# A language-model layer on one core: split input stored by token tile, and layer norm's scaling on ScalarE

## The chip, the cores and the metric

One core of a Trainium2 chip runs the whole program. The metric is device time in microseconds (us), the median of several executions. Engines are TensorE (PE; its weight loads are PEld), VectorE (DVE), ScalarE (ACT), GpSimd (POOL) and SyncE (SP), which here only issues DMAs; SPq rows are its DMA issues.

## What is computed

Eight sequences of 512 tokens pass through an embedding with a low-rank correction, one Mamba block and one gated expert block, each block behind a layer norm. The reference, cut to what matters here:

```python
h = orig_W[ids] + where(mask, delta_table[idx], 0)         # embedding, (8, 512, 1024)

def _layernorm(x, axis=-1, eps=1e-05):
    m = jnp.mean(x, axis=axis, keepdims=True)
    v = jnp.var(x, axis=axis, keepdims=True)
    return (x - m) / jnp.sqrt(v + eps)

proj = _layernorm(h) @ W_in.T                              # (1024 -> 4096)
u, gate = jnp.split(proj, 2, axis=-1)
u = silu(causal_conv4(u) + conv_b)
dt, Bm, Cm = rmsnorm of the three parts of u @ Wx.T
delta = softplus(dt @ Wdt.T + dt_bias)
state = exp(delta * A) * state + (delta * u) * Bm          # scan over 512 tokens
y = (state . Cm + u * D) * silu(gate)
h = h + y @ W_out.T
h = h + expert_block(_layernorm(h))
```

## The kernel before, in words

The program has four stages, one after the other, with a barrier between them. Only the first two are touched.

**Embedding stage** (`embed_phase`, 32 tiles of 128 tokens, all engines in one software pipeline; `run_tiles` calls `tile(b, t)` four times for each of 8 batches). For tile v: DVE writes the row numbers (`find_row`) and the hit mask (`mask`); POOL gathers 128 rows of 4 KB (`base`); PE multiplies the mask with the correction table (`correct`, L205); DVE adds both (`token`: `h0`, L294), takes statistics (L297) and joins them to mean and variance (`mv`, L300); ACT takes the square root (`deviation`: `std`, L236); DVE inverts it and writes the normalized tile (`norm`: `rstd` L305, `xln` L307); PE turns it in 8 blocks (`turn`: `p_tr`, L212); ACT copies the turned tile from PSUM as the high part (`xhl[.., 0]`, the `scalar.copy` of L243) and DVE subtracts it to get the low part (`xhl[.., 1]`, L321). SP stores `h0` (L158) and the pair of parts, 1 MB a tile (L164). Every engine's queue is fixed by its own `tile` function. In loop step t DVE does `find_row(t+4)`, `mask(t+3)`, `token(t+2)`, `norm(t+1)`, then waits for the high part of tile t and writes its low part; ACT does `deviation(t+2)` and the high part of t; PE does `correct(t+3)` and `turn(t+1)`. `h0`, `xln`, `xhl` and `p_tr` have two buffers each.

**Mamba stage** (`mamba_phase`). The split input of one batch lies on chip as `xln` (128 partitions, 2 parts, 8 blocks of 128 features, 512 tokens), 32 KB a partition. `in_mm` (L718) multiplies it with two-part weights: for one of 16 channel groups 24 matmuls make u and 24 the gate, each with 512 moving columns. A load of one half (4 of the 8 feature blocks, 2 MB) is one DMA (`load_xln`, L507). At the stage's start PE does the projections of batch 0 alone (16 channel groups), then both batches' work is interleaved: while the scan of one batch runs (POOL forms `db`, ACT `da`, DVE scans at L1037 and multiplies with C at L1047, PE sums over states in `p_y` L736), PE makes the projections of the next batch. In the last but one pair of a batch SP waits for the first half of the last gate product (`gh_mm`) and for its end (`g_mm`), and loads the two halves for the batch after next. The next step's u product (L718) waits for the first half at its start and for the second half after 12 of its 24 matmuls, and the scan's sums of that step stand behind it in PE's queue. In the turn between the batch-0 projections and the first scan, SP also has the loads of small parameters, the store of B and C (`store_bc`) and their broadcast loads behind these two.

Of the kernel before, what the change touches and what calls it, by code (L numbers as in the profile page):

```python
# [80 lines left out]
def embed_phase(nc, io, scr):  # L81
    with ExitStack() as ctx:
# [26 lines left out]
        rstd = m.sb("rstd", [P, 2, 1])  # L109
        eps = m.sb("eps", [P, 1])  # L110
# [21 lines left out]
        rstd_ok = m.sem("rstd_ok")  # L132
        xln_ok = m.sem("xln_ok")
# [10 lines left out]
        def _(sp):  # L144
# [15 lines left out]
            def tile(b, t, more):  # L160
                if more(t + 2):
                    store_h0(b, t + 2)
                sp.wait_ge(lo_ok, TT * b + t + 1)
                sp.dma_start(one(scr["xln"], b).rearrange("p e k (t n) -> p e k t n", t=TT)[:, :, :, t]  # L164
                             .rearrange("p e k n -> p (e k) n"),
                             xhl[:, t % 2].bitcast(F32).rearrange("p e (k n) -> p (e k) n", k=KH)
                             ).then_inc(x_st[t % 2], 16)
# [59 lines left out]
        def _(act):  # L227
# [9 lines left out]

            def tile(b, t, more):
                if more(t + 2):
                    deviation(b, t + 2)  # L240
                act.wait_ge(tr_mm, TT * b + t + 1)
                act.wait_ge(x_st[t % 2], 32 * b + 16 * (t // 2) + 16)
                nc.scalar.copy(xhl[:, t % 2, 0], p_tr[t % 2][:, :]).then_inc(hi_ok, 1)  # L243

            for v in range(2):
                deviation(0, v)
            run_tiles(act, tile)

        @block.vector
        def _(dve):  # L250
# [51 lines left out]
            def norm(b, v):  # L302
# [4 lines left out]
                dve.tensor_scalar(xln[:, s], h0[:, s], mv[:, s, 0:1], rstd[:, s, 0:1],  # L307
                                  ALU.subtract, ALU.mult).then_inc(xln_ok, 1)
# [34 lines left out]
def mamba_phase(nc, io, scr):  # L343
# [9 lines left out]
    with ExitStack() as ctx:  # L353
# [5 lines left out]
        xln = m.sb("xln", [P, 2, KH, L], F32R)  # L359
# [123 lines left out]
        def _(sp):  # L483
# [21 lines left out]
            def load_xln(b, half):  # L505
                at = slice(KH // 2 * half, KH // 2 * (half + 1))
                sp.dma_start(xln[:, :, at, :].bitcast(F32), one(scr["xln"], b)[:, :, at, :]).then_inc(xln_ld[half], 16)  # L507
# [203 lines left out]
        def _(pe):  # L711
            def in_mm(s, part, ks, ok, bank=p_in, x_b=None):
                for k in ks:
                    if x_b is not None and k == KH // 2:
                        pe.wait_ge(xln_ld[1], 16 * (x_b + 1))
                    at = (2 * k + part) * P
                    for n_, (a, c) in enumerate(((0, 0), (1, 0), (0, 1))):
                        mm = pe.matmul(bank[:], w[:, s, a, at:at + P], xln[:, c, k, :],  # L718
# [72 lines left out]
            def step(s, ps, pi, b, nxt=False, close=False, last_x=False, norm=False, ahead=False, split=False):  # L791
                def inputs_ready(x_b):
                    pe.wait_ge(w_ld[s], 48 * (pi - PAIRS + 1))
                    pe.wait_ge(xln_ld[0], 16 * (x_b + 1))
                    pe.wait_ge(gn_ok, 2 * pi + s + 1)

                if ps is None:
# [3 lines left out]
                    else:  # L801
                        pe.wait_ge(wlo_ok, 2 * t + 2)
                        pe.wait_ge(xln_ld[0], 16)
# [816 lines left out]
def build(nc, io, out):  # L1620
    scr = {
        "h0": nc.dram_tensor("h0_scratch", (BATCH * TT, P, H), F32).ap(),
        "xln": nc.dram_tensor("xln_scratch", (BATCH, P, 2, KH, L), F32).ap(),
# [31 lines left out]
```

## Time and profile before

| what | value |
|---|---|
| median of 3 runs | 5243.32 us (5243.01 to 5250.71) |
| the profiled execution, its own time | 5242.57 us |
| its span | 5241.0 us |
| PE, DVE, POOL, ACT busy | 89%, 79%, 61%, 49% of the span |
| mean granted TensorE clock | 0.951 of full speed |
| embedding stage | 0 to 223 us |
| projections of batch 0 alone | 239 to 434 us |
| scans | 446 to about 3900 us |
| the last two stages | after that, to 5241 us |

A timeline row reads: start, busy time, engine, source line, operation, output tile <- input tiles, shape of both, how many were merged; in brackets the engine's idle time before it and what ended that. A row that merges several has the time from the first start to the last end. The rows used are in a section of their own below.

### The profile page before, as it was taken

To read this page: it belongs to the slowest core of one execution; us is meant where nothing else is said; L and a number is where in the kernel's file an instruction comes from. 1 tells how busy PE (TensorE), PEld (TensorE's weight loads), DVE (VectorE), ACT (ScalarE), POOL (GpSimd) and SP (SyncE) were. 2 spreads that over 40 slices of the span, in tenths; PEclk is the share of its full clock that TensorE was granted. 3 is DMA by queue.
4 is the path that set the end of the run, shared out by engine and by line. 5 is a ranking of instruction groups with operands and counts; after the bars stand their busy time and mean duration, and the time that the engine had idled before them with its cause. 6 is when DMAs were issued, how large, how long until landed. Compare 5 with 4: busy or idle time off the path is not lost. (4 is left out here: it accounts for less than half of the span.)

```text
span 5241.0 us, 71652 instructions
## 1 busy us (share of the span) xinstructions
PE 4642.7 (89%) x22420; PEld 3511.5 (67%) x22420; DVE 4117.9 (79%) x3307; ACT 2592.1 (49%) x4598; POOL 3188.8 (61%) x1444
## 2 busy tenths in 40 slices
PE   8798999999899899999989989975554999998999
PEld 4476766666666666667667767764443888886777
DVE  7634999999999899999989989999995333334444
ACT  1243666666666566666656666665553111112221
POOL 1003998899899899889989989999992000000000
PEclk9998999999999999999999999996667999999999
DMA  9986335434433533443453353322004555542111
GB/s 289 347 319 268 132 131 190 176 132 166 177 135 135 205 135 135 166 178 133 166 192 129 133 222 135 134 89 76 23 23 129 144 144 145 145 127 94 69 67 64
DMA packets 435429, 785.56 MB, mean 150 GB/s; under 512 B 56849, under 2 KB 272817, under 8 KB 396098
## 3 DMA queue, kind: packets, MB, share of 16 engines
q1 hardware_dynamic: 426114, 750.60, 41.8%
q0 software_dynamic: 4608, 16.78, 1.0%
q10 hardware_dynamic: 4608, 16.78, 0.8%
q8 instruction: 72, 1.18, 0.1%
q14 instruction: 27, 0.22, 0.0%
HBM read 564.36 MB, written 219.69 MB: 150 GB/s over the span
## 5 line engine op out<-in xcount | busy, mean ns | idle before, releaser
L670 POOL TENSOR_TENSOR ssm_db<-ssm_du,ssm_b_all 128x1024 f32<-128x1024 f32 x1024 | 2405.5, 2380 | 92.6 <-DVE ssm_da L1037 39.2
L1037 DVE TENSOR_TENSOR_SCAN ssm_da<-ssm_da,ssm_db 128x1024 f32<-128x1024 f32 x768 | 1753.4, 2283 | 20.7 <-POOL ssm_db L670 12.3
L718 PE MATMUL ssm_p_in<-ssm_xln,ssm_w 128*128 128x512 f32 x5712 | 1457.0, 408 | 108.0 <-issue 32.3
L718 PEld LDWEIGHTS ssm_p_in<-ssm_xln,ssm_w 128*128 128x128 f32 x5712 | 1071.1, 192 | 387.2 <-issue 79.9
L870 ACT ACTIVATE ssm_da<-ssm_delta,ssm_par 128x511 f32<-128x511 f32 x2048 | 1327.6, 680 | 0.0
L736 PE MATMUL ssm_p_y<-ssm_ident,ssm_h 128*128 128x128 f32 x8192 | 1091.5, 285 | 184.8 <-POOL ssm_h L677 144.7
L736 PEld LDWEIGHTS ssm_p_y<-ssm_ident,ssm_h 128*128 128x128 f32 x8192 | 981.0, 148 | 359.6 <-POOL ssm_h L677 199.2
L1047 DVE TENSOR_TENSOR ssm_h<-ssm_da,ssm_c_all 128x1024 f32<-128x1024 f32 x768 | 940.1, 1224 | 86.7 <-PE ssm_p_y L736 46.0
L1199 PE MATMUL out_p_o<-out_wo_hl,out_y_hl 128*128 128x512 f32 x3072 | 705.0, 391 | 48.4 <-DVE out_wo_hl L1270 38.4
L677 POOL TENSOR_TENSOR ssm_h<-ssm_h,ssm_c_all 128x1024 f32<-128x1024 f32 x256 | 605.8, 2366 | 232.8 <-DVE ssm_h L1037 232.8
L1199 PEld LDWEIGHTS out_p_o<-out_wo_hl,out_y_hl 128*128 128x128 f32 x3072 | 578.3, 189 | 175.0 <-issue 32.0
L868 ACT COPY ssm_da<-ssm_reset 128x2 f32<-128x2 f32 x1024 | 167.5, 164 | 949.0 <-DVE ssm_h L1047 807.9
L1037 DVE TENSOR_TENSOR_SCAN ssm_h<-ssm_da,ssm_db 128x1024 f32<-128x1024 f32 x256 | 583.3, 2279 | 0.0
L775 PE MATMUL ssm_p_in<-ssm_u_raw,ssm_taps 128*128 128x512 f32 x880 | 413.7, 613 | 5.3 <-ACT ssm_u_raw L897 3.3
L684 POOL TENSOR_TENSOR ssm_du<-ssm_delta,ssm_u 128x512 f32<-128x512 f32 x128 | 163.3, 1276 | 294.5 <-DVE ssm_delta L1053 294.5
L1257 DVE TENSOR_TENSOR out_h<-out_h,out_p_o 128x1024 f32<-128x1024 f32 x32 | 39.1, 1221 | 357.9 <-PE out_p_o L1199 357.9
L1209 ACT ACTIVATE out_g<-out_g 128x2048 f32<-128x2048 f32 x32 | 61.3, 1917 | 461.8 <-DVE out_h L1257 450.3
L775 PEld LDWEIGHTS ssm_p_in<-ssm_u_raw,ssm_taps 128*128 128x128 f32 x880 | 161.3, 193 | 189.1 <-issue 163.5
L760 PE MATMUL ssm_p_dt<-ssm_dt_hl,ssm_wdt 65*128 65x512 f32 x384 | 135.0, 464 | 153.1 <-issue 110.4
L760 PEld LDWEIGHTS ssm_p_dt<-ssm_dt_hl,ssm_wdt 65*128 65x128 f32 x384 | 70.6, 210 | 208.7 <-issue 201.0
L1401 PE MATMUL ffn_p_z<-ffn_wz_hl,ffn_x_hl 128*128 128x512 f32 x768 | 196.2, 404 | 0.4 <-DVE ffn_x_hl L1507 0.4
L909 ACT COPY ssm_yt<-ssm_p_y 128x512 f32<-128x512 f32 x128 | 74.8, 585 | 237.0 <-PE ssm_p_y L736 237.0
(135 smaller groups left out, 3535.8 us busy)
## 6 DMA issues: line engine op xcount, KB each, us to landing
ssm_w<-w_scratch SPq DMA_DIRECT2D x112, 2048.0 KB, 8.2
xln_scratch<-emb_xhl SPq DMA_DIRECT2D x32, 1024.0 KB, 8.7
ssm_xln<-xln_scratch SPq DMA_DIRECT2D x16, 2048.0 KB, 10.3
w_scratch<-ssm_w SPq DMA_DIRECT2D x16, 2048.0 KB
u_scratch<-ssm_u_new SPq DMA_DIRECT2D x128, 256.0 KB, 3.3
g_scratch<-ssm_g_new SPq DMA_DIRECT2D x128, 256.0 KB, 3.6
ssm_u<-u_scratch SPq DMA_DIRECT2D x128, 256.0 KB, 3.0
ssm_b_all<-bc_scratch SPq DMA_DIRECT2D x64, 512.0 KB, 9.7
```

The lines of the kernel that those rows point to most:

```text
L670: pool.tensor_tensor(db[:, j % DR], du[:, s:s + 1, :].to_broadcast([P, G, L]), b_all[:, G * j:G * j + G, :], ALU.mult).then_inc(db_ok, 1)
L677: pool.tensor_tensor(h[:, j % HR], h[:, j % HR], c_all[:, G * j:G * j + G, :], ALU.mult).then_inc(hc_pool, 1)
L718: mm = pe.matmul(bank[:], w[:, s, a, at:at + P], xln[:, c, k, :], start=(k == 0 and n_ == 0), stop=(k == KH - 1 and n_ == 2))
L736: mm = pe.matmul(p_y[:, at], h[:, j % HR, n_, at], ident[:], is_transpose=True, start=(j == 0 and n_ == 0 and t == 0), stop=(j == NG - 1 a ...
L760: mm = pe.matmul(p_dt[:], wdt[:, s, a, :], dt_hl[:, c, :], start=(n_ == 0), stop=(n_ == 2))
L775: mm = pe.matmul(p_in[:], taps[:, s, k, :], u_raw[:, TAPS - 1 - k:TAPS - 1 - k + L], start=(k == 0), stop=(k == TAPS - 1))
L868: nc.scalar.copy(da[:, j % 2, :, 0:1], reset[:])
L870: a = nc.scalar.activation(da[:, j % 2, n_, 1:L], delta[:, s, 1:L], ACT.Exp, scale=par[:, s, G * j + n_:G * j + n_ + 1])
L1037: dve.tensor_tensor_scan(at.rearrange("p n l -> p (n l)"), da[:, j % 2].rearrange("p n l -> p (n l)"), db[:, j % DR].rearrange("p n l -> p ...
L1047: dve.tensor_tensor(h[:, j % HR], da[:, j % 2], c_all[:, G * j:G * j + G, :], ALU.mult).then_inc(hc_ok, 1)
L1199: mm = pe.matmul(p_o[s][:, 512 * c:512 * c + 512], ys[s][:, a, k, :], wo_hl[:, e, k, 512 * c:512 * c + 512], start=(k == 0 and n_ == 0), s ...
L1401: mm = pe.matmul(p_z[:], x_hl[:, a, k, :], wz_hl[:, e, k, :], start=(k == 0 and n_ == 0), stop=(k == KH - 1 and n_ == 2))
```

## The change

Three things change. First, ACT does layer norm's scaling in the embedding stage: DVE makes a per-token shift (minus mean times inverse deviation) in a small instruction, and ACT writes `xln` as `h0 * rstd + shift`. Second, the scratch tensor in memory is laid out by token tile, so a tile's store writes one piece of 8 KB a partition where it wrote 16 of 512 bytes. Third, the copy on chip in the Mamba stage is laid out by token tile as well: a half is loaded by four DMAs of 512 KB in pieces of 2 KB (before: one of 2 MB in pieces of 8 KB), and each of `in_mm`'s matmuls reads its 512 moving columns as four runs of 128, 8 KB apart.

```diff
@@ SP, embedding
-                sp.dma_start(one(scr["xln"], b).rearrange("p e k (t n) -> p e k t n", t=TT)[:, :, :, t]
-                             .rearrange("p e k n -> p (e k) n"),
-                             xhl[:, t % 2].bitcast(F32).rearrange("p e (k n) -> p (e k) n", k=KH)
-                             ).then_inc(x_st[t % 2], 16)
+                sp.dma_start(one(scr["xln"], TT * b + t).rearrange("p e k n -> p (e k n)"),
+                             xhl[:, t % 2].bitcast(F32).rearrange("p e h -> p (e h)")).then_inc(x_st[t % 2], 16)
@@ ACT, embedding
+            def norm(b, v):
+                s, i = v % 2, TT * b + v
+                act.wait_ge(shift_ok, i + 1)
+                nc.scalar.activation(xln[:, s], h0[:, s], ACT.Identity, scale=rstd[:, s, 0:1],
+                                     bias=shift[:, s, 0:1]).then_inc(xln_ok, 1)
+
             def tile(b, t, more):
                 if more(t + 2):
                     deviation(b, t + 2)
+                if more(t + 1):
+                    norm(b, t + 1)
                 act.wait_ge(tr_mm, TT * b + t + 1)
                 act.wait_ge(x_st[t % 2], 32 * b + 16 * (t // 2) + 16)
                 nc.scalar.copy(xhl[:, t % 2, 0], p_tr[t % 2][:, :]).then_inc(hi_ok, 1)
...
+            norm(0, 0)
             run_tiles(act, tile)
@@ DVE, embedding
-                dve.tensor_scalar(xln[:, s], h0[:, s], mv[:, s, 0:1], rstd[:, s, 0:1],
-                                  ALU.subtract, ALU.mult).then_inc(xln_ok, 1)
+                dve.tensor_scalar(shift[:, s], mv[:, s, 0:1], rstd[:, s, 0:1], -1.0,
+                                  ALU.mult, ALU.mult).then_inc(shift_ok, 1)
@@ Mamba stage
-        xln = m.sb("xln", [P, 2, KH, L], F32R)
+        xln = m.sb("xln", [P, TT, 2, KH, P], F32R)
@@ SP
-                sp.dma_start(xln[:, :, at, :].bitcast(F32), one(scr["xln"], b)[:, :, at, :]).then_inc(xln_ld[half], 16)
+                for t in range(TT):
+                    sp.dma_start(xln[:, t, :, at].bitcast(F32), one(scr["xln"], TT * b + t)[:, :, at]
+                                 ).then_inc(xln_ld[half], 16)
@@ PE
-                        pe.wait_ge(xln_ld[1], 16 * (x_b + 1))
+                        pe.wait_ge(xln_ld[1], 16 * TT * (x_b + 1))
...
-                        mm = pe.matmul(bank[:], w[:, s, a, at:at + P], xln[:, c, k, :],
+                        mm = pe.matmul(bank[:].rearrange("p (t n) -> p t n", t=TT), w[:, s, a, at:at + P],
+                                       xln[:, :, c, k, :],
                                        start=(k == 0 and n_ == 0), stop=(k == KH - 1 and n_ == 2))
```

The other waits for `xln_ld` count 16 * TT for each batch in the same way.

How the instructions stand in ACT's queue in one step of the embedding loop, before (an even t; REGISTER_ALU and ISA rows handle loop counters and waits; a number after L is the source line of that version):

```order
L236 ACTIVATE emb_std<-emb_mv,emb_eps 128x1 [waits emb_mv_ok]
L242 REGISTER_ALU [waits emb_tr_mm]
L243 CAST emb_xhl<-emb_p_tr 128x1024 [waits emb_x_st0]
L235 REGISTER_ALU
L236 ACTIVATE emb_std<-emb_mv,emb_eps 128x1 [waits emb_mv_ok]
```

And the same place of ACT's queue in the changed kernel:

```order
L236 ACTIVATE emb_std<-emb_mv,emb_eps 128x1 [waits emb_mv_ok]
L241 ACTIVATE emb_xln<-emb_h,emb_shift,emb_rstd 128x1024 [waits emb_shift_ok]
L250 REGISTER_ALU [waits emb_tr_mm]
L251 CAST emb_xhl<-emb_p_tr 128x1024 [waits emb_x_st0]
L235 REGISTER_ALU
L236 ACTIVATE emb_std<-emb_mv,emb_eps 128x1 [waits emb_mv_ok]
```

The 128x1024 activation of tile t+1 stands between the root of tile t+2 and the high part of tile t; no table load stands in the loop in either version.

DVE's queue in one step of the same loop, before:

```order
L297 BN_STATS emb_stat<-emb_h 128x6
L298 ISA
L300 BN_AGGR emb_mv<-emb_stat 128x2 [waits emb_stats_ok]
L305 RECIPROCAL emb_rstd<-emb_std 128x1 [waits emb_std_ok]
L307 TENSOR_SCALAR emb_xln<-emb_h,emb_mv,emb_rstd 128x1024 [waits emb_rstd_ok]
L321 TENSOR_TENSOR emb_xhl<-emb_p_tr,emb_xhl 128x1024 [waits emb_hi_ok]
```

And DVE's queue at that place in the changed kernel:

```order
L306 BN_STATS emb_stat<-emb_h 128x6
L307 ISA
L309 BN_AGGR emb_mv<-emb_stat 128x2 [waits emb_stats_ok]
L314 RECIPROCAL emb_rstd<-emb_std 128x1 [waits emb_std_ok]
L316 TENSOR_SCALAR emb_shift<-emb_mv,emb_rstd 128x1 [waits emb_rstd_ok]
L330 TENSOR_TENSOR emb_xhl<-emb_p_tr,emb_xhl 128x1024 [waits emb_hi_ok]
```

The 128x1024 instruction between the reciprocal and the low part has become one of 128x1; the low part still waits for the high part (`emb_hi_ok`).

SP's queue in the turn from the batch-0 projections to the first scan, before:

```order
L507 DMA ssm_xln<-xln_scratch 128x2x2048 [waits ssm_gh_mm]
L507 DMA ssm_xln<-xln_scratch 128x2x2048 [waits ssm_g_mm]
L529 DMA u_scratch<-ssm_u_new 128x512 [waits ssm_un_ok]
L531 DMA g_scratch<-ssm_g_new 128x512 [waits ssm_gn_ok]
L493 DMA ssm_par<-in_par 128x17
L494 DMA ssm_wdt<-w_scratch 65x2x128
L517 DMA ssm_u<-u_scratch 128x512 [waits ssm_u_st1]
L547 DMA bc_scratch<-ssm_xn 32x512 [waits ssm_xn_ok]
```

And there in the changed kernel:

```order
L517 DMA ssm_xln<-xln_scratch 128x2x512 [waits ssm_gh_mm]
L517 DMA ssm_xln<-xln_scratch 128x2x512 x3
L517 DMA ssm_xln<-xln_scratch 128x2x512 [waits ssm_g_mm]
L517 DMA ssm_xln<-xln_scratch 128x2x512 x3
L540 DMA u_scratch<-ssm_u_new 128x512 [waits ssm_un_ok]
L542 DMA g_scratch<-ssm_g_new 128x512 [waits ssm_gn_ok]
```

Six more issues stand ahead of the five DMAs that lead to the store of B and C.

## Rows read from the trace of the kernel before

**Rows 1.** Windows: length, busy us of PE, PEld, DVE, ACT, POOL, clock, DMA share, GB/s.

```profile
50.00:200.00 150.00, 144.09 (x302) 68.66 (x301) 131.52 (x251) 29.86 (x50) 22.86 (x25) 1.00 1.07 351
250.00:430.00 180.00, 180.00 (x748) 139.66 (x747) 68.25 (x74) 77.41 (x100) 0.00 (x0) 1.00 0.86 312
500.00:3500.00 3000.00, 2776.02 (x14214) 2064.51 (x14212) 2888.86 (x1768) 1953.55 (x3642) 2706.95 (x1206) 0.98 0.43 153
```

**Rows 2.** Timeline of one tile of the embedding stage.

```profile
105.67 0.21 DVE L300 BATCH_NORM_AGGREGATE emb_mv<-emb_stat 128x2 f32<-128x12 f32 x1 [0.15 <-DVE emb_stat L297]
105.79 0.11 DVE L305 RECIPROCAL emb_rstd<-emb_std 128x1 f32<-128x1 f32 x1
105.91 0.29 ACT L236 ACTIVATE emb_std<-emb_mv,emb_eps 128x1 f32<-128x1 f32 x1 [4.86 <-DVE emb_mv L300]
105.94 0.81 DVE L307 TENSOR_SCALAR emb_xln<-emb_h,emb_mv,emb_rstd 128x1024 f32<-128x1024 f32 x1
106.11 0.99 ACT L243 CAST emb_xhl<-emb_p_tr 128x1024 fp32r<-128x1024 f32 x1
106.81 1.97 PE L212 MATMUL emb_p_tr<-emb_ident,emb_xln 128*128 128x128 f32 x8 [0.16 <-DVE emb_xln L307]
107.14 1.22 DVE L321 TENSOR_TENSOR emb_xhl<-emb_p_tr,emb_xhl 128x1024 fp32r<-128x1024 f32 x1 [0.39 <-ACT emb_xhl L243]
108.92 3.78 PE L205 MATMUL emb_p_tab<-emb_table,emb_hit 64*128 64x512 f32 x4
...
111.65 0.21 DVE L300 BATCH_NORM_AGGREGATE emb_mv<-emb_stat 128x2 f32<-128x12 f32 x1 [0.15 <-DVE emb_stat L297]
```

**Rows 3.** Waits from 20 to 215 us: total us, times, longest us.

```profile
DVE emb_xhl L321 <- ACT emb_xhl L243: 12.9, 31, 1.3
...
ACT emb_xhl L243 <- DMA xln_scratch<-emb_xhl: 2.4, 1, 2.4
```

**Rows 4.** ACT groups by line: count, then busy us, mean ns, idle before.

```profile
L890 ACT ACTIVATE ssm_conv<-ssm_p_in,ssm_wx 128x512 f32<-128x512 f32 x12 | 9.3, 778 | 32.5 <-PE ssm_p_in L718 32.5
...
L909 ACT COPY ssm_yt<-ssm_p_y 128x512 f32<-128x512 f32 x121 | 70.8, 585 | 209.9 <-PE ssm_p_y L736 209.9
...
L931 ACT ACTIVATE ssm_u_new<-ssm_conv 128x512 f32<-128x512 f32 x13 | 8.2, 632 | 21.9 <-DVE ssm_conv L1026 21.9
```

**Rows 5.** Timeline of the embedding stage's end.

```profile
206.34 0.21 DVE L300 BATCH_NORM_AGGREGATE emb_mv<-emb_stat 128x2 f32<-128x12 f32 x1 [0.15 <-DVE emb_stat L297]
...
215.06 1.01 ACT L243 CAST emb_xhl<-emb_p_tr 128x1024 fp32r<-128x1024 f32 x1 [3.86 <-DMA xln_scratch<-emb_xhl]
...
223.14 0.35 SPq L485 DMA_DIRECT2D ssm_ident<-in_ident  x1
```

**Rows 6.** SP's DMA queue q1, 100 to 200 us, then 226 to 245 us.

```profile
q1 hardware_dynamic: 36972, 26.07, 81.0%
```

```profile
q1 hardware_dynamic: 928, 7.31, 99.3%
```

**Rows 7.** Timeline of the Mamba stage's start.

```profile
238.66 5.47 PE L718 MATMUL ssm_p_in<-ssm_xln,ssm_w 128*128 128x512 f32 x12 [11.22 <-DMA ssm_xln<-xln_scratch]
```

**Rows 8.** Timeline of the turn to the first scan.

```profile
431.26 3.35 SPq L507 DMA_DIRECT2D ssm_xln<-xln_scratch  x2
...
437.24 0.52 SPq L517 DMA_DIRECT2D ssm_u<-u_scratch  x1
...
439.84 0.35 SPq L547 DMA_DIRECT2D bc_scratch<-ssm_xn  x1
...
448.42 0.33 SPq L566 DMA_DIRECT2D ssm_b_all<-bc_scratch  x1
```

**Rows 9.** Timeline where a new batch's input arrives during the scan.

```profile
1727.92 4.22 SPq L507 DMA_DIRECT2D ssm_xln<-xln_scratch  x2
...
1741.93 4.62 PE L718 MATMUL ssm_p_in<-ssm_xln,ssm_w 128*128 128x512 f32 x12 [1.84 <-DMA ssm_xln<-xln_scratch]
...
1748.25 1.23 DVE L1047 TENSOR_TENSOR ssm_h<-ssm_da,ssm_c_all 128x1024 f32<-128x1024 f32 x1 [1.97 <-PE ssm_p_y L736]
```

More of the change, by code:

```diff
@@ L109, in embed_phase @@
         rstd = m.sb("rstd", [P, 2, 1])
+        shift = m.sb("shift", [P, 2, 1])
         eps = m.sb("eps", [P, 1])
@@ L132, in embed_phase @@
         rstd_ok = m.sem("rstd_ok")
+        shift_ok = m.sem("shift_ok")
         xln_ok = m.sem("xln_ok")
@@ L793, in inputs_ready @@
                     pe.wait_ge(w_ld[s], 48 * (pi - PAIRS + 1))
-                    pe.wait_ge(xln_ld[0], 16 * (x_b + 1))
+                    pe.wait_ge(xln_ld[0], 16 * TT * (x_b + 1))
                     pe.wait_ge(gn_ok, 2 * pi + s + 1)
@@ L802, in step @@
                         pe.wait_ge(wlo_ok, 2 * t + 2)
-                        pe.wait_ge(xln_ld[0], 16)
+                        pe.wait_ge(xln_ld[0], 16 * TT)
                     pe.wait_ge(tap_ok, TAPS * (t + 1))
@@ L1622, in build @@
         "h0": nc.dram_tensor("h0_scratch", (BATCH * TT, P, H), F32).ap(),
-        "xln": nc.dram_tensor("xln_scratch", (BATCH, P, 2, KH, L), F32).ap(),
+        "xln": nc.dram_tensor("xln_scratch", (BATCH * TT, P, 2, KH, P), F32).ap(),
         "w": nc.dram_tensor("w_scratch", (DT, P, 2, WU + P), F32).ap(),
```

## Prediction

> **What bounds the kernel now.** I read four views, in this order. The windows tell which engine limits which stage [rows 1]: in the embedding stage PE is busy 144 of 150 us and DVE 131.5, and the DMA share is at its limit, so three resources look like the bound. In the projections of batch 0 PE is busy all of 180 us. In the scans DVE is busy 2889 of 3000 us and PE 2776, so DVE is the bound and PE has little to spare. The timeline of one embedding tile then tells which of the three sets the pace there [rows 2]. From one statistics join to the next is 111.65 - 105.67 = 5.98 us. The loop that closes over this is: DVE joins the statistics (ends 105.88), ACT takes the root (105.91), ACT copies the high part (106.11 to 107.10), DVE starts the low part (107.14) and goes on without a gap worth naming to the next join. DVE writes `xln` (105.94 to 106.75) inside ACT's time, and still idles 0.39 us before the low part; the view of waits has this 31 times, 12.9 us in all [rows 3]. So DVE's queue with a piece of ACT in it sets the pace. The store is no bound: ACT waited for it once, 2.4 us [rows 3]. PE is just behind: 3.78 us of `correct` and 1.97 us of `turn` are 5.75 of the 5.98 us [rows 2]. The last views are the timelines at the three kinds of places where the split input is loaded [rows 7 to 9].
>
> **The scaling on ACT.** In the changed queue the 128x1024 activation of tile t+1 stands between the root of t+2 and the high part of t. The root of t+2 waits for DVE's join in this same step, and DVE's low part of t waits for the high part. So the new instruction lies inside the loop, between the two ends that DVE waits across; what it replaces on DVE was hidden in that wait. Its length is not in the trace. The nearest row is the activation with a scale and a bias for each partition on 512 columns, 778 ns [rows 4]. The other 512 columns cost 990 ns (the copy of 1024 columns [rows 2]) less 585 (the copy of 512 [rows 4]), about 408 with the unrounded 993. The input comes from SBUF and not PSUM: 632 against 585 ns [rows 4] adds 47. Sum 1.23 us. ACT starts its next instruction before the last one's end: the root takes 0.29 us, the copy begins 0.20 after it [rows 2], so 0.09 overlap, and the loop grows by 1.14 us. The lower bound leaves out what the two operands add: 632 + 408 - 90 = 0.95 us. The upper one adds 0.05 us for the shift coming later than the root has passed: `xln` began at 105.94, so a small shift instruction of about the reciprocal's 0.11 us ends at 106.05 and ACT could begin at about 106.1, where the copy began; I take 0.
>
> The step is then 5.98 + 1.14 = 7.12 us. PE gets `xln` at 106.11 + 1.23 = 107.34, 0.5 us later than its 106.81, with 5.75 us of work in 7.12: it is not the bound. DVE ends the shift at about 106.05 and starts the low part at 107.14 + 1.14 = 108.28: its wait grows from 0.39 to 2.2 us. POOL's gathers and both stores keep pace with a slower loop. Nothing else covers the 1.14 us. There are 32 tiles; the join of tile 2 is the first in the loop and that of tile 31 the last, so 29 intervals: 29 x 1.14 = **+33.1 us**, between 27.6 and 34.5.
>
> **The stage's end.** From the last join (206.34 + 0.21 = 206.55) to the next stage's first instruction at 223.14 are 16.6 us [rows 5]. The chain now goes through the last three stores: the high part of tile 31 waited 3.86 us for the store of tile 29. In the changed kernel: high part of 29 late by 1.14, its low part done 3.6 us after the join, the store of 1 MB in 8 KB pieces about 5 us, high and low part of tile 31 2.2 us, the last store another 5, 0.2 to the barrier: 16.0 us. That is **-0.6 us**; from -3 (both stores at 4 us) to +0.5.
>
> **The loads in smaller pieces.** Two rows of the DMA queue give the cost of a piece [rows 6]. In the embedding stage 36972 packets took 81.0% of 16 engines in 100 us: 35.1 ns each, of 705 bytes in the mean. At the next stage's start 928 packets took 99.3% of 16 engines in 19 us: 325 ns each, of 7.9 KB. The line through both rises by (325 - 35.1) / (7.88 - 0.705) = 40.4 ns a KB, so 35.1 - 28.5 = 6.6 ns are left at zero bytes. One piece of 8 KB becomes four: 3 x 6.6 = 20 ns on 325. A batch's 4 MB are 512 pieces of 8 KB, 32 on each engine: 32 x 20 ns = 0.6 us. Bounds: 0, and 1.2 us where the cost is twice that. A gain is possible only if four small DMAs start flowing sooner than a large one; that is a rival.
>
> Where it falls on the path: (a) the start: PE's first matmuls wait 11.22 us for the first half [rows 7], the projections of batch 0 leave PE no gap [rows 1], so +0.6. (b) The turn to the first scan: the store of B and C is issued at 439.84 and the broadcasts that wait for it at 448.42, 8.6 us for a small store behind 4 MB of input [rows 8]: +0.6. SP's six further issues cost 6 x 0.65 = 3.9 us, but the first half's issues lie in SP's wait for the gate product (the second half went out at 431.26 + 3.35 - 0.6 = 434.0), so 3 x 0.65 = 1.95 us count. SP was free at 437.76 and issued the store at 439.84: 2.08 us of cover for 1.95, so nothing; without that cover all 1.95. (c) Six times in the scan: PE waits 1.84 us for the second half, and its 12 matmuls then take 4.62 us against 180/748 x 12 = 2.9 at full clock [rows 1, 9]; DVE then idles 1.97 us for PE's sums [rows 9]. PE late is DVE late here, so 6 x 0.6 = +3.6. Together **+4.8 us**, between 0 and 9.6, and up to 3 more where the two places that kept the full clock lose it too.
>
> What the Trainium skill would make of this: its page "DMA: Bandwidth & Descriptors", section "Specifications", gives 512 B as the smallest transfer at line rate. By that, 2 KB pieces cost nothing against 8 KB ones, the 4.8 us are 0 and the sum below would be 32.5 us. The rows speak against it as far as they go: the queue that mostly moved 512 B pieces had 705 B in 35.1 ns, 20 GB/s an engine, and the one with 7.9 KB pieces 24.
>
> **Matmuls that read four runs.** No row has a moving operand in several runs. The nearest one-run rows give 240 ns a matmul of 512 columns [rows 1]; the three jumps are long contiguous runs apart, and I take 0. Upper bound: four matmuls of 128 columns instead. `turn` makes 8 of these in 1.97 us [rows 2], but in another number format with several passes, so it says only that a jump is not free for certain. A rival takes it.
>
> **The sum.** 33.1 - 0.6 + 4.8 = 37.3 us. On the profiled execution's own time, 5242.57 + 37.3 = 5279.9; the median of the runs shown is 0.75 above that execution, so **5280.6 us**. Its own range: 5243.3 + 27.6 - 3 + 0 = 5268 to 5243.3 + 34.5 + 0.5 + 9.6 + 3 = 5291. A measurement of this kernel can tell about 0.2%, 10.5 us, from no change.
>
> **Rivals.**
>
> 1. *The store in 512-byte pieces held the embedding loop, and the activation finds room* (faster). The DMA share is 1.07 in the windows [rows 1]. With 8 KB pieces the 1 MB costs each engine 8 x 325 ns = 2.6 us where it cost at most 128 x 35 = 4.5; PE's 5.75 us would be the next bound. The loop gains 0.23 x 29 = 6.7 us, the end at most the 3.86 + 2.4 us of waits: 5243.3 - 13 = 5230. It decides only if ACT's high part waits for the store and not for the root in most steps; the one wait of 2.4 us speaks against it, and the queue order too. Chance 0.03.
>
> 2. *The scaling is partly covered*: the shift and the activation of t+1 do not wait for the join of this step, so an activation that starts early would be free. For it: both inputs of tile t+1 exist before. Against: ACT's queue is in order and the root of t+2 stands ahead. If it held, only the loads and the end are left: 5243.3 - 0.6 + 4.8 = 5247.5, no change. Chance 0.04.
>
> 3. *Four small loads land sooner than one large one.* From the first issue to PE's start on the second half are 14.0 us [rows 9], and the transfer itself needs 32 x 325 ns = 10.4; the rest is latency and issue, and quarters may shorten it. The wait of 1.84 us could go, and DVE's with it: about 10 us less over six places instead of 3.6 more, 5280.6 - 13.6 = 5267. Against: both halves were in the queue before the first had landed, so most of that latency lies beside transfer already. Chance 0.08.
>
> 4. *Jumps slow the matmuls.* At 20 ns each, a batch's projections alone on PE grow by 16 x 48 x 20 ns = 15 us plus two more groups, 2; in the scan PE has 48 x 20 ns = 1 us more in a step with 7% to spare of 27 us, so perhaps a third shows, 110 x 0.3 = 33: 5332. Chance 0.04.
>
> 5. *PE's clock falls in the embedding loop*, since PE now idles in it: its two idle stretches share 7.12 - 5.75 = 1.4 us a tile. After 1.84 us idle the clock was at its lower level, 1.2 GHz [rows 9]. At half speed PE's 5.75 us are 11.5 and bound the loop, which makes PE busy and the clock return; if a fifth of the tiles ran so, 6 x 4.4 = 26: 5308. Chance 0.05.
>
> **How the numbers follow.** Forecast 0.76, rivals 0.03, 0.04, 0.08, 0.04, 0.05. Its own range holds most of the forecast and borders on rival 3; the range is 5267 to 5294, three us wider above for a brief loss of clock in the embedding loop. Faster by over 0.2% (below 5232.8): rival 1, 0.03. Within: rival 2 and its neighbourhood, 0.05. Slower: the rest, 0.92.
>
> **What would show it.** Right: a period of about 7.1 us between the joins (L309) in the embedding stage; the activation L241 at 1.2 us, ACT's wait before the high part gone and DVE's before the low part at about 2.2 us; the Mamba stage's first instruction near 256; the first scan's wait for its input and PE's waits for `xln` each up to a us longer; matmuls of L729 at the same 240 ns. Wrong: a period near 6 us (rival 2), one near 5.8 (rival 1), shorter waits for `xln` (3), more than 180 us for 748 matmuls (4), a clock under 1.00 in the embedding windows (5).

## The result, and the profile after

The changed kernel takes 5281.2 us (median of 4 runs, 5279.8 to 5282.3) against 5245.0 for the kernel before (four runs, measured alongside): ratio 1.007, 95% interval 1.0055 to 1.0085. It is slower by about 36 us. The forecast was 5280.6 us, 5267 to 5294. The profiled execution has a span of 5279.9 us against 5241.0, 38.9 more. Where they lie:

| stretch | before | after | difference | forecast |
|---|---|---|---|---|
| 29 steps of the embedding loop (joins of tiles 2 to 31) | 172.75 | 208.15 | +35.4 | +33.1 |
| from the last join to the Mamba stage | 16.59 | 14.29 | -2.3 | -0.6 |
| Mamba stage to the first output addition | 3829.7 | 3835.2 | +5.5 | +4.8 |
| the rest | 1188.2 | 1188.5 | +0.3 | 0 |

(The tile 2 join, from which the first row counts, came at 33.54 us and before at 33.59.)

One tile of the embedding stage in the changed kernel, from its timeline; it answers to [rows 2]:

```profile
105.90 0.21 DVE L309 BATCH_NORM_AGGREGATE emb_mv<-emb_stat 128x2 f32<-128x12 f32 x1 [0.15 <-DVE emb_stat L306]
106.02 0.11 DVE L314 RECIPROCAL emb_rstd<-emb_std 128x1 f32<-128x1 f32 x1
106.14 0.29 ACT L236 ACTIVATE emb_std<-emb_mv,emb_eps 128x1 f32<-128x1 f32 x1 [4.83 <-DVE emb_mv L309]
106.17 0.21 DVE L316 TENSOR_SCALAR emb_shift<-emb_mv,emb_rstd 128x1 f32<-128x1 f32 x1
106.42 1.24 ACT L241 ACTIVATE emb_xln<-emb_h,emb_shift,emb_rstd 128x1024 f32<-128x1024 f32 x1
107.56 0.99 ACT L251 CAST emb_xhl<-emb_p_tr 128x1024 fp32r<-128x1024 f32 x1
...
108.59 1.23 DVE L330 TENSOR_TENSOR emb_xhl<-emb_p_tr,emb_xhl 128x1024 fp32r<-128x1024 f32 x1 [2.21 <-ACT emb_xhl L251]
```

Read down the starts: root 106.14, activation 106.42, high part 107.56, low part 108.59. Before, the high part began 0.20 us after the root; now it begins 1.42 after it. DVE's idle time before the low part is 2.21 us where it was 0.39. Its wait in total went from 12.9 us in 31 times [rows 3] to this:

```profile
DVE emb_xhl L330 <- ACT emb_xhl L251: 68.3, 31, 2.2
```

The window that answers to the first of [rows 1] (length, busy us of PE, PEld, DVE, ACT, POOL, clock, DMA share, GB/s):

```profile
50.00:200.00 150.00, 120.14 (x252) 57.41 (x252) 97.48 (x210) 49.57 (x64) 19.67 (x21) 1.00 0.80 292
```

PE, DVE and the DMA engines are all less busy than before, in the same 150 us: nothing is at its limit, and the stage is slower. The bound is a chain through two engines. PE is 80% busy and its granted clock stays at 1.00.

The stage's end, from the timeline; it answers to [rows 5]:

```profile
249.55 1.01 ACT L251 CAST emb_xhl<-emb_p_tr 128x1024 fp32r<-128x1024 f32 x1 [1.45 <-DMA xln_scratch<-emb_xhl]
250.59 1.23 DVE L330 TENSOR_TENSOR emb_xhl<-emb_p_tr,emb_xhl 128x1024 fp32r<-128x1024 f32 x1 [1.24 <-ACT emb_xhl L251]
256.19 0.35 SPq L494 DMA_DIRECT2D ssm_ident<-in_ident  x1
```

The wait for the store of two tiles ago is 1.45 us and was 3.86. From the last low part's end, 251.82, to the next stage are 4.4 us.

Two of the places where a new batch's input arrives during the scan, the first and the third of six, from the timelines of SP and PE; the last rows answer to [rows 9]:

```profile
884.26 6.97 SPq L517 DMA_DIRECT2D ssm_xln<-xln_scratch  x8
...
900.78 4.60 PE L729 MATMUL ssm_p_in<-ssm_xln,ssm_w 128*128 128x512 f32 x12 [3.12 <-DMA ssm_xln<-xln_scratch]
```

```profile
1767.39 6.63 SPq L517 DMA_DIRECT2D ssm_xln<-xln_scratch  x8
...
1777.43 4.62 PE L729 MATMUL ssm_p_in<-ssm_xln,ssm_w 128*128 128x512 f32 x12 [1.89 <-DMA ssm_xln<-xln_scratch]
...
1783.41 3.07 PE L729 MATMUL ssm_p_in<-ssm_xln,ssm_w 128*128 128x512 f32 x12 [1.36 <-DMA ssm_xln<-xln_scratch]
```

From SP's first issue to PE's start on the second half are 16.5 and 16.0 us, where they were 14.0. What that costs differs: the first place ends 4.1 us later than before (from SP's issue to DVE's `ssm_xn`, 38.5 us against 34.4), the second 2.2, the other four between 0.6 sooner and 0.5 later. The clock explains the difference, below.

### The profile page after: what moved, and what is told of

It is laid out like the page before. It is cut to its first block and busy times, and to the rows that moved or that the text cites. A ratio compares the mean times of both kernels' runs of the same rounds, so it can differ in the third digit from the quotient of the medians.

```text
span 5279.9 us, 71804 instructions
## 1 busy us (share of the span) xinstructions
PE 4648.7 (88%) x22420; PEld 3513.3 (67%) x22420; DVE 4099.4 (78%) x3307; ACT 2630.9 (50%) x4630; POOL 3188.7 (60%) x1444
## 5 line engine op out<-in xcount | busy, mean ns | idle before, releaser
L729 PE MATMUL ssm_p_in<-ssm_xln,ssm_w 128*128 128x512 f32 x5712 | 1460.1, 409 | 112.4 <-DMA ssm_xln<-xln_scratch 33.6
L729 PEld LDWEIGHTS ssm_p_in<-ssm_xln,ssm_w 128*128 128x128 f32 x5712 | 1072.7, 193 | 393.2 <-issue 86.8
```

The lines of the kernel that those rows point to most:

```text
L729: mm = pe.matmul(bank[:].rearrange("p (t n) -> p t n", t=TT), w[:, s, a, at:at + P], xln[:, :, c, k, :], start=(k == 0 and n_ == 0), stop= ...
```

## Experiments

Eleven kernels. Each was run beside the kernel before; times are medians.

### Which of the changes costs the time

**Only the layouts.** The scaling goes back to VectorE, all else as changed.

```diff
-                dve.tensor_scalar(shift[:, s], mv[:, s, 0:1], rstd[:, s, 0:1], -1.0,
-                                  ALU.mult, ALU.mult).then_inc(shift_ok, 1)
+                dve.tensor_scalar(xln[:, s], h0[:, s], mv[:, s, 0:1], rstd[:, s, 0:1],
+                                  ALU.subtract, ALU.mult).then_inc(xln_ok, 1)
```

> The changed kernel with layer norm's scaling back on VectorE; both layout changes stay. Theory (the activation inside the loop between root and high part is nearly the whole loss): the embedding joins are 5.98 us apart as before, the stage ends near 220 us (before: 223.1, changed: 256.2), and only the Mamba stage's loss stays, 38.9 - 33.0 = 5.9 us: in all 5245.0 - 3 + 6 = 5248 us. Rival (the store's new pieces or the layout slow the embedding loop): joins further apart than 6.2 us and a time above 5255.

Measured: 5244.3 us, ratio 0.9998 (0.9989 to 1.0008). Joins 5.958 us apart, Mamba stage from 219.74, and 3834.6 us from there to the first output addition. The embedding stage gains 3.4 us by the larger pieces of the store, all in its end; the Mamba stage loses 4.9 against the one profile of before. All four profiles with the changed kernel's loads have 3831.9 to 3835.2 us there, 3833.9 in the mean, and the three with the old loads 3826.0 to 3830.6, 3828.8 in the mean: 5.1 us.

**Only the scaling.** The kernel before with `norm` on ScalarE as in the change, layouts and DMAs untouched.

> The kernel before with the scaling moved to ScalarE and nothing else; memory layout, loads and matmul operands as before. Theory: joins 7.2 us apart, first instruction of the Mamba stage near 258.5 us (223.1 + 29 x 1.22), nothing further is lost: 5280 us. Rival (the loss needs the new layout too): below 5265.

Measured: 5278.9 us, ratio 1.0068 (1.0051 to 1.0085); joins 7.176 us apart, Mamba stage from 257.81. The two parts are separate, and the scaling is the whole of what can be seen in the total time.

### Is it the work or its place

**High part before the scaling.** The changed kernel with two statements of ScalarE's step swapped.

```diff
             def tile(b, t, more):
                 if more(t + 2):
                     deviation(b, t + 2)
-                if more(t + 1):
-                    norm(b, t + 1)
                 act.wait_ge(tr_mm, TT * b + t + 1)
...
                 nc.scalar.copy(xhl[:, t % 2, 0], p_tr[t % 2][:, :]).then_inc(hi_ok, 1)
+                if more(t + 1):
+                    norm(b, t + 1)
```

> The changed kernel with two rows swapped in ScalarE's step: root of t+2, then the high part of t, then the activation of t+1. Same work on the same engines. Theory (it is the place in the queue, not the work): VectorE's wait before the low part falls back from 2.2 to about 0.4 us, joins 5.9 to 6.1 us apart, 5281.2 - 34 = 5247 us. Rival (1.2 us more of ScalarE per tile cost their time wherever they stand, or the turn that comes later becomes the bound): joins above 6.8 us, 5270 us or more.

Measured: 5246.0 us, ratio 1.0004 (0.9995 to 1.0014); joins 5.960 us apart. From its timeline:

```profile
106.08 0.29 ACT L236 ACTIVATE emb_std<-emb_mv,emb_eps 128x1 f32<-128x1 f32 x1 [3.72 <-DVE emb_mv L309]
...
106.28 0.99 ACT L249 CAST emb_xhl<-emb_p_tr 128x1024 fp32r<-128x1024 f32 x1
107.17 1.24 ACT L241 ACTIVATE emb_xln<-emb_h,emb_shift,emb_rstd 128x1024 f32<-128x1024 f32 x1
107.31 1.22 DVE L330 TENSOR_TENSOR emb_xhl<-emb_p_tr,emb_xhl 128x1024 fp32r<-128x1024 f32 x1 [0.99 <-ACT emb_xhl L249]
```

The same activation of 1.24 us now runs beside the low part. The wait before the low part is 0.99 us, not the 0.4 that was expected: 0.39 plus what DVE no longer has to do between join and low part (0.81 less the shift's 0.21). The expectation forgot that; the loop closes at the same place and the extra wait is free. The work cost nothing that can be measured, its place cost 35 us.

**High part first.** ScalarE's step as high part of t, root of t+2, scaling of t+1.

```diff
             def tile(b, t, more):
-                if more(t + 2):
-                    deviation(b, t + 2)
-                if more(t + 1):
-                    norm(b, t + 1)
                 act.wait_ge(tr_mm, TT * b + t + 1)
...
                 nc.scalar.copy(xhl[:, t % 2, 0], p_tr[t % 2][:, :]).then_inc(hi_ok, 1)
+                if more(t + 2):
+                    deviation(b, t + 2)
+                if more(t + 1):
+                    norm(b, t + 1)
```

> The changed kernel with ScalarE's step as high part of t, root of t+2, activation of t+1, so that the low part of t no longer waits for this step's statistics. Theory: VectorE has about 5.0 us of work in a step and no longer waits for ScalarE; TensorE's 5.75 us become the bound, joins 5.8 to 5.9 us apart; against the version with root, high part, activation 3 to 5 us less: 5243 us. Rival (VectorE is the bound at any order): no difference to that version.

Measured: 5234.9 us, ratio 0.9983 (0.9973 to 0.9993), faster than the kernel before. Joins 5.613 us apart, lower than the 5.8 expected. The window of this kernel, columns as above:

```profile
50.00:190.00 140.00, 140.00 (x300) 68.12 (x300) 113.67 (x250) 63.21 (x75) 22.48 (x24) 1.00 0.99 373
```

PE has no gap left, so this is its pace. The 5.75 us that I had added up for it, 3.78 and 1.97, were merged rows whose ends overlap the next row's start; the real sum is 5.61. With the high part out of the way of the statistics, the DVE loop of 5.96 us is gone, and the scaling on ScalarE leaves DVE at 81% busy. No run has the high part first with the scaling still on VectorE. An estimate from [rows 1], 131.52 us busy in 150 at 5.96 us a tile, gives DVE 5.2 us of work a tile, which would fit into 5.61 too. So the runs show that the order and the move together gain here, not that the gain needs the move.

**High part first, old layouts.** The same order in the kernel before, with its 512-byte stores.

> The kernel before with the scaling on ScalarE in the order high part, root, activation; layouts, stores of 512-byte pieces and loads as before. Two theories. (A) The 512-byte store is no bound even at the faster pace: embedding joins 5.61 us apart as with 8 KB stores, 5245 - 9.5 = 5235 us or a little less. (B) With 512-byte pieces the queues move at most about 350 GB/s (the rate that the kernel before showed at a share of 1.07), and 2.1 MB a tile need 5.9 us: joins 5.9 us apart, ScalarE waiting for the store of two tiles ago, 5244 us.

Measured: 5234.0 us, ratio 0.9976 (0.9965 to 0.9986); joins 5.613 us apart. That is theory (A). Its window and its largest wait for a store (total us, times, longest):

```profile
50.00:190.00 140.00, 140.00 (x301) 68.16 (x300) 115.28 (x250) 59.75 (x75) 22.48 (x24) 1.00 1.09 377
```

```profile
ACT emb_xhl L249 <- DMA xln_scratch<-emb_xhl: 67.7, 21, 3.8
```

The DMA engines moved 377 GB/s with 512-byte pieces, more than the 351 that the kernel before showed at a share of 1.07. A share above 1 was no limit: those 351 were what the loop asked for, and the forecast's reading of the share as "at its limit" was wrong. The 512-byte pieces do cost the DMA engines time: the share is 1.09 for 377 GB/s here and 0.99 for 373 with 8 KB pieces, and at the pace of before 1.07 for 351 against 0.96 for 350 with only the layouts changed. ScalarE waits for the store in two tiles of three, but ends before PE needs it. So the larger pieces of the store buy nothing in the loop, at this pace either; they buy 1 to 3.5 us at the stage's end (14.4 us against 15.4 in this pair, 13.05 against 16.59 with the scaling on VectorE).

### What the loads lose

All of these were read by one number, the time from SP's first issue to PE's start on the second half, at the six places in the scans. Here they stand together.

The last column is the rate of the DMA engines from 2 to 10 us after that first issue.

| kernel | layout | DMAs a half | piece | time, us | GB/s |
|---|---|---|---|---|---|
| before | old | 1 | 8 KB | 14.0 to 14.4 | 402 to 410 |
| two loads, 8 KB | old | 2 | 8 KB | 13.5 to 13.8 | 417 to 423 |
| four loads, 4 KB | old | 4 | 4 KB | 13.7 to 14.5 | 396 to 416 |
| four loads, 2 KB | old | 4 | 2 KB | 15.4 to 16.5 | 321 to 331 |
| half-major | token tile | 1 | 4 KB | 14.1 to 14.9 | 399 to 404 |
| two loads, 2 KB | token tile | 2 | 2 KB | 14.5 to 14.8 | 390 to 396 |
| half-major, four loads | token tile | 4 | 4 KB | 14.9 to 15.6 | 319 to 338 |
| changed | token tile | 4 | 2 KB | 15.3 to 16.5 | 295 to 338 |

The kernels of the first part agree: 13.9 to 14.5 us in the two with the loads of before, 15.1 to 17.0 in the three with those of the changed kernel.

**Four loads in the old layout.**

```diff
-                sp.dma_start(xln[:, :, at, :].bitcast(F32), one(scr["xln"], b)[:, :, at, :]).then_inc(xln_ld[half], 16)
+                for k in range(KH // 2 * half, KH // 2 * (half + 1)):
+                    sp.dma_start(xln[:, :, k, :].bitcast(F32), one(scr["xln"], b)[:, :, k, :]
+                                 ).then_inc(xln_ld[half], 16)
```

> The kernel before, with each half of a batch's input loaded by four DMAs of one feature block (512 KB, pieces of 2 KB); both layouts, the stores and the matmul operands as before. Theory (the loads lose by their smaller pieces, whatever the layout): in the scans PE starts on the second half about 16 us after SP's first issue (before: 14.0, changed: 16.0 to 16.5), the queue moves 330 to 350 GB/s during the load (before 380 over the same stretch), whole time 5 us above the kernel before: 5250 us. Rival (the layout by token tile is to blame, in memory or in the matmuls' reading): 14.0 us, 380 GB/s and 5245 us.

Measured: 5249.3 us, ratio 1.0008 (0.9998 to 1.0017, so the total alone does not settle it), 3836.3 us from the Mamba stage's start to the first output addition against 3829.7. The old layout loses as much as the new one. The same 8 us of the load, 2.1 to 10.1 us after SP's first issue, in the profiles of the kernel before and of this one (columns as above):

```profile
1730.00:1738.00 8.00, 6.78 (x44) 5.36 (x43) 7.93 (x6) 4.08 (x11) 7.07 (x4) 1.00 0.98 407
```

```profile
1736.60:1744.60 8.00, 5.82 (x40) 4.52 (x38) 7.93 (x6) 4.08 (x11) 7.07 (x4) 1.00 1.00 331
```

The DMA engines are as busy and move a fifth less. The rival, that the layout is to blame, is out as the only cause.

**Two loads of 2 KB pieces.**

```diff
-                for t in range(TT):
-                    sp.dma_start(xln[:, t, :, at].bitcast(F32), one(scr["xln"], TT * b + t)[:, :, at]
-                                 ).then_inc(xln_ld[half], 16)
+                for e in range(2):
+                    src = scr["xln"][bass.ds(TT * b, TT)][:, :, e, at].rearrange("t p k n -> p t (k n)")
+                    sp.dma_start(xln[:, :, e, at].bitcast(F32).rearrange("p t k n -> p t (k n)"),
+                                 src).then_inc(xln_ld[half], 16)
```

> The changed kernel with two DMAs of 1 MB for a half (one for each part, all four token tiles) in place of four of 512 KB; the pieces stay at 2 KB. Theory (size of the pieces): second half still about 16 us after the first issue, 330 to 350 GB/s. Rival (number of DMAs, SP's issues of 0.57 us each): the second half's issues end 1.2 us after its first and the wait falls by 1 us or more, to 15 us or less.

Measured: one execution of 5282.0 us; 14.5 to 14.8 us, so the rival's number. Pieces of 2 KB in two DMAs cost 0.2 to 0.7 us against the kernel before, near the forecast's price of 0.6, but 1.0 us in the mean against two DMAs of 8 KB pieces (next experiment). Yet the Mamba stage is no shorter than in the changed kernel (3835.6 us): an earlier landing did not become an earlier end. The trace shows what took the gain. PE waited longer between the two halves than in the changed kernel, and in five of the six places its second 12 matmuls ran wholly or in part at the lower clock, 4.4 to 5.5 us where full clock takes 3.07. In the second place the mean granted clock over them was 0.50, 1.2 GHz all the way:

```profile
1339.33 5.49 PE L730 MATMUL ssm_p_in<-ssm_xln,ssm_w 128*128 128x512 f32 x12 [3.53 <-DMA ssm_xln<-xln_scratch]
```

**Two loads of 8 KB pieces, four of 4 KB pieces**, both in the old layout:

```diff
+                for e in range(2):
+                    sp.dma_start(xln[:, e, at, :].bitcast(F32), one(scr["xln"], b)[:, e, at, :]
+                                 ).then_inc(xln_ld[half], 16)
```

```diff
+                for e in range(2):
+                    for k in range(KH // 2 * half, KH // 2 * (half + 1), 2):
+                        sp.dma_start(xln[:, e, k:k + 2, :].bitcast(F32), one(scr["xln"], b)[:, e, k:k + 2, :]
+                                     ).then_inc(xln_ld[half], 16)
```

> The kernel before with each half loaded by two DMAs of 1 MB (one for each part), pieces of 8 KB as before. Known so far, time from SP's first issue to PE's start on the second half in the scans: one DMA of 8 KB pieces 14.0 us, one of 4 KB pieces 14.4, two of 2 KB pieces 14.7, four of 2 KB pieces 15.4 to 16.5. If the size of the pieces sets this, 14.0 us here; if the number of DMAs does, 14.6 us or more.

> The kernel before with each half loaded by four DMAs of 512 KB in pieces of 4 KB (one part, two feature blocks each). If the size of the pieces sets the landing, 14.4 us from SP's first issue to PE's start on the second half, as with one DMA of 4 KB pieces; if the number of DMAs does, 15.3 us or more, as with four of 2 KB pieces.

Measured, one execution each: 5243.4 and 5248.7 us, beside 5248.3 for one of the kernel before; 13.5 to 13.8 and 13.7 to 14.5 us. Neither expectation was met, both kernels land sooner in the mean than either theory said, 13.6 and 14.0 us. Two or four DMAs alone cost nothing; two of 8 KB pieces even gain 0.4 us. Each theory that has one cause fails: not the number (four of 4 KB are fast), not the size (two of 2 KB are nearly fast).

**Half-major layout**, within a token tile first half, then second half of the features, one DMA with 4 KB pieces a half, with ScalarE's high part first:

```diff
-        xln = m.sb("xln", [P, TT, 2, KH, P], F32R)
+        xln = m.sb("xln", [P, TT, 2, 2, KH // 2, P], F32R)
...
+                src = scr["xln"][bass.ds(TT * b, TT)][:, :, half].rearrange("t p e k n -> p t (e k n)")
+                sp.dma_start(xln[:, :, half].bitcast(F32).rearrange("p t e k n -> p t (e k n)"),
+                             src).then_inc(xln_ld[half], 16)
...
-                                       xln[:, :, c, k, :],
+                                       xln[:, :, k // (KH // 2), c, k % (KH // 2), :],
```

> The version with ScalarE's step as high part, root, activation, and a third layout: within a token tile the two halves of the features lie one after the other, so that a half is one DMA of 2 MB in pieces of 4 KB and the store still writes 8 KB. Theory (size of the pieces): load between the two, second half about 14.8 us after the first issue; embedding loop as in the version with 8 KB stores, 5.61 us; 5231 us. Rival (pieces below 8 KB all cost the same, or the four runs of the matmul do): 16 us, 5235 us.

Measured: 5230.7 us, ratio 0.9969 (0.9958 to 0.9981), the lowest median of all, though its interval overlaps those of the other kernels with the high part first. 14.1 to 14.9 us, joins 5.613 us apart, Mamba stage 3828.7 us, within the spread of the kernels with the old load (3826.0 to 3830.6). The matmuls still read four runs.

**The same with four loads**, one for each token tile:

```diff
+                for t in range(TT):
+                    sp.dma_start(xln[:, t, half].bitcast(F32), one(scr["xln"], TT * b + t)[:, half]
+                                 ).then_inc(xln_ld[half], 16)
```

> The version with ScalarE's step as high part, root, activation and with the two halves one after the other in a token tile, now with four DMAs of 512 KB for a half, one for each token tile, pieces of 4 KB. It differs from the changed kernel's loads only in the size and neighbourhood of its pieces; layout by token tile, number of DMAs and the matmul's four runs are the same. If the 2 KB pieces are what the changed kernel's loads lose by, PE starts on the second half 13.8 us after SP's first issue, as with four DMAs of 4 KB in the old layout, and the time is 5229 to 5231 us; if the layout by token tile has a part in it, 15 us or more and 5235 us.

Measured: 5236.2 us, ratio 0.9979 (0.9969 to 0.9988), 14.9 to 15.6 us. That meets the expectation for a part of the layout. Four DMAs of 4 KB pieces lost 0.8 us in the mean against one DMA here, and none in the old layout, so which four slices are taken matters too. One slice for each token tile was in both kernels of the new layout that were slow. The Mamba stage took 3835.9 us, as long as in the changed kernel although PE starts on the second half 0.7 us sooner; no run shows where the rest went.

What stays open is why. Slow were four DMAs of 2 KB pieces in either layout, and of 4 KB pieces when each takes one token tile. For four DMAs of 4 KB pieces the two layouts differ by 1.3 us, but these two kernels differ in ScalarE's order and in the matmul's reading as well, so their place alone was not tested. The low rate is also no fixed rate of such loads, it stands at their beginning. In the scans the changed kernel moves 272 to 344 GB/s from 2 to 10 us after the first issue and 399 to 406 from there to 13 us, with the same DMAs. At the Mamba stage's start it moves 350 GB/s in the first 8 us, where the kernel before has 398; the 8 us that begin 10 us after the first issue show:

```profile
269.50:277.50 8.00, 4.69 (x12) 3.39 (x12) 2.49 (x2) 1.22 (x2) 0.00 (x0) 1.00 1.06 399
```

SP's eight issues take 6.5 to 8.2 us at these places and so fall into the slow part. That they are its cause is not shown: four DMAs of 4 KB pieces in the old layout take 5.5 us to issue and are not slow.

## Why the prediction was right, step by step

**The loop.** The mechanism was as put: the activation stands between the two ends that DVE waits across; the kernel with only the scaling shows it alone, and the one with the high part before the scaling takes it away without taking any work away. The size was 1.22 us and not 1.14. The activation's length was right, 1.24 us against 1.23, and so was the overlap: the high part starts 1.14 after it. The part I set to 0 is 0.08: the shift takes 0.21 us and not the reciprocal's 0.11, so the activation starts 0.28 after the root and not 0.20. That is 29 x 0.08 = 2.3 us, and it puts the term at 35.4, above its upper bound of 34.5.

**The stage's end.** Forecast -0.6, measured -2.3, inside its bounds. The step that was mis-sized is the store of 8 KB pieces, taken as 5 us: from the last low part's end to the barrier's end are 4.4 us where 5.8 were before, and the slot two tiles back came free after 3.9 us. This error and the last one cancel by luck: 33.1 against 32.5 for the whole stage.

**The price of a piece.** 0.6 us for a batch's load was the mis-sized term of the forecast. Two loads of 2 KB pieces show 0.2 to 0.7; the four of the changed kernel show 1.0 to 2.5, 1.85 in the mean. The term missed that the four DMAs move 295 to 338 GB/s with engines as busy, where one moves 402 to 410; it took the number of DMAs as free and the price as one of pieces alone.

**Where it falls.** (a) The start: PE began on the second half 18.37 us after the first issue, 18.08 before: 0.3, forecast 0.6. (b) The turn: from the first input load to the broadcast of B are 17.88 us and were 17.16, +0.7 as forecast; SP's further issues were hidden, but barely. Store of B and C in the changed kernel, from the timeline; it answers to [rows 8]:

```profile
464.60 5.38 SPq L517 DMA_DIRECT2D ssm_xln<-xln_scratch  x8
...
472.57 0.60 SPq L528 DMA_DIRECT2D ssm_u<-u_scratch  x1
...
473.22 0.48 SPq L558 DMA_DIRECT2D bc_scratch<-ssm_xn  x1
```

SP ends the load of u at 473.17 and issues the store at 473.22: the cover of 2.08 us is used up to 0.05. But the 0.7 us did not stay. DVE's first long wait for PE after the turn fell from 5.90 us to the one in this row, and from the turn's load to the next batch's load are 419.66 us against 419.67 before:

```profile
531.01 1.23 DVE L1059 TENSOR_TENSOR ssm_h<-ssm_da,ssm_c_all 128x1024 f32<-128x1024 f32 x1 [5.12 <-PE ssm_p_y L748]
```

The step that failed here is that a scan which starts later ends later; the shorter wait says that PE's products for the next batch set the end.

(c) Six times 0.6 was forecast. PE's start on the second half came 2.5, 2.2, 2.0, 1.6, 1.7 and 1.0 us later after SP's first issue, 11.1 in sum. DVE's `ssm_xn` came 4.1, 2.2, 0.5, 0.05 and 0.2 later and in the last place 0.55 sooner, 6.5 in sum. The difference is the clock of the second 12 matmuls. At a granted clock of 1.00 they take 3.07 us; where it was at 1.2 GHz for most of them, 0.63 in the mean, they take 4.6. In the kernel before that was so in the last four places, in the changed kernel in the first alone. The rows of the second place, before:

```profile
1297.69 3.06 PE L718 MATMUL ssm_p_in<-ssm_xln,ssm_w 128*128 128x512 f32 x12 [0.87 <-DMA ssm_xln<-xln_scratch]
1302.60 3.06 PE L718 MATMUL ssm_p_in<-ssm_xln,ssm_w 128*128 128x512 f32 x12 [1.86 <-DMA ssm_xln<-xln_scratch]
```

And in the changed kernel:

```profile
1337.36 4.59 PE L729 MATMUL ssm_p_in<-ssm_xln,ssm_w 128*128 128x512 f32 x12 [2.35 <-DMA ssm_xln<-xln_scratch]
1343.07 3.07 PE L729 MATMUL ssm_p_in<-ssm_xln,ssm_w 128*128 128x512 f32 x12 [1.12 <-DMA ssm_xln<-xln_scratch]
```

From the second place on the clock falls in the changed kernel at the first 12 matmuls. These end before the second half lands, 15.1 us after the issue against 16.2 in the second place, so the lower clock costs nothing there, and the second 12 run at full clock again. With this each place adds up: the first is 2.5 later and pays 1.5 for the clock, 4.1; the second is 2.2 later and pays nothing; in the last four the kernel before had paid 1.55 for the clock and the changed one has not, so 2.0, 1.6, 1.7 and 1.0 become 0.5, 0.05, 0.2 and -0.55. In the third place PE ends its 24 matmuls 19.1 us after the issue against 18.6.

So 5.5 us against a forecast of 4.8 is luck in part. The landing was priced at a third of what it took, the turn's 0.6 us were no cost, and the clock gave back 4.6 us net of the 11.1. The stage as a whole lost 5.5, 0.3 of it at its start, so 1.3 of the 6.5 were made good elsewhere; no row read here tells where. The forecast had the clock only as "up to 3 more where the two places that kept the full clock lose it too", in its bounds and not in its sum, and not the way in which four places regain it. Which places keep the full clock is also not fixed by the kernel: with the same loads as before, the kernel with only the scaling kept it in the second 12 matmuls of the first, fourth and fifth place, the one with the high part first and old layouts in the second and third.

**The rule on line rate.** The page "DMA: Bandwidth & Descriptors" of the Trainium skill, section "Specifications", puts the smallest transfer at line rate at 512 B. For the store no run reaches a limit that could test it: 377 GB/s with 512-byte pieces is what the loop asked for, at a share of 1.09 against 0.99 for 373 with 8 KB pieces, so the smaller pieces are not free. For the loads the runs do not agree with it as it stands: 331 GB/s in a load of 2 KB pieces in four DMAs, 407 with 8 KB pieces in one.

**The rivals.** The store as the bound (1): refuted, the old layouts with the high part first ran their 512-byte stores at 5.613 us a tile. The covered scaling (2): refuted, joins 7.18 us apart; but what it would need, another order in ScalarE's queue, is what the kernels with the high part ahead of the scaling do. Quarters that land sooner (3): refuted in the changed kernel; two quarters of 8 KB pieces did land 0.4 us sooner. Jumps that slow the matmul (4): refuted, the mean of L729 is 409 ns where L718 had 408, and 24 in a row took 5.76 us in both kernels. The clock in the embedding loop (5): refuted, 1.00 in the window above.

## What to carry to other kernels

Before work is moved to an idle engine, find the wait on that engine's queue that the bound closes over, and put the work behind the instruction that ends it, never ahead: the same 1.24 us cost 35 us ahead of the high part, nothing behind it, and with the root moved behind too, the stage became 12 us faster than it was (with the larger pieces of the store; 11 without). An engine at 20% busy time can still be on the path for every microsecond that is added to it. A load's price isn't read from its pieces alone: one DMA of larger pieces that still fits the new layout took 3828.7 us for the Mamba stage, as before, where four small ones took 5 us more.

## What was not expected of the hardware

- A DMA share above 1 was no sign of a limit: 351 GB/s at 1.07 and 377 at 1.09 with the same 512-byte stores, as the loop asked for them.
- From 2 to 10 us after the first issue in the scans, four DMAs of 512 KB in 2 KB pieces ran at 295 to 338 GB/s where one of 2 MB in 8 KB pieces had 402 to 410 and two of 1 MB in 2 KB pieces 390 to 396. From 10 to 13 us the same four had 399 to 406.
- A shift of 128x1 with two operands for each partition took 0.21 us on VectorE, twice a reciprocal of the same shape.
- PE's clock makes lateness cheap or dear, and the length of one wait does not tell which. In the kernel before, 12 matmuls after a wait of 1.86 us took 3.06 us and after one of 1.84 us 4.62; in the kernel with the high part first a wait of 3.01 us left them at 3.07. In the last four places of the changed kernel the fall moved from the second 12 matmuls to the first, which end inside a wait, and 6.3 us of later landing cost 0.2.
